# One tile in four of a row scatter moved from the pass of sums into the third edge pass

## The chip, the cores and the metric

The kernel runs on 1 core of a Trainium2 chip. The metric is the device time of one execution in microseconds, the median of several runs. The engines are TensorE (PE, with its weight loads PEld), VectorE (DVE), ScalarE (ACT), GpSimd (POOL) and SyncE (SP); 16 DMA engines move data for them. SP issues the plain DMAs (queue q1), POOL the indirect ones (queue q0), whose descriptors it makes itself.

## The reference

Four graph layers over 100000 nodes of 128 features and 25000 edges, sorted by target; each layer is added to its input and the rows are normalised:

```python
edge_index = jnp.stack([src, dst])
x = _layernorm(x + _L0_gnn_ref(x, ..., edge_index), axis=-1)   # max over the edges of a node
x = _layernorm(x + _L1_gnn_ref(x, edge_index, ...), axis=-1)   # softmax attention over the edges
x = _layernorm(x + _L2_gnn_ref(x, edge_index, ...), axis=-1)   # gated messages, summed at the source
x = _layernorm(x + _L3_gnn_ref(x, edge_index, ...), axis=-1)   # mean of the messages, then an MLP
```

In the second layer a node with edges gets a sum over them, and in the third the message of a node is read at the target and added up at the source:

```python
h = jnp.tanh(x @ W_sim + b_sim)
weights = jax.nn.sigmoid((h @ w_vec + b_vec)[:, 0])
row, col = (edge_index[0], edge_index[1])
msg = x[col] * weights[col][:, None]
readout = jax.ops.segment_sum(msg, row, num_segments=x.shape[0])
prompts = jax.nn.relu(readout @ W1 + b1) @ W2 + b2
return x + prompts
```

Call the nodes' rows behind the second layer x2.

## The kernel before, in words

Edges are handled in 49 groups of 512, each as K = 4 tiles of 128 edges. The kernel is a chain of passes, each a block of its own in which the five engines run their programs side by side; a pass begins when the one before has ended on all engines. First all nodes are taken through the layers as if they had no edges (`pass_nodes_a`, which writes the table of x2, `tables[1]`), then the edge passes correct the nodes that have some: `pass_l0`, `pass_l1_logits`, `pass_l1_softmax`, `pass_l1_sums`, `pass_l2`; then `pass_nodes_b` takes all nodes on, and `pass_l3` is the fourth edge pass.

Every pass is a software pipeline. A step handles one group in each of its stages, and a lag of n means the group that entered n steps ago. All five engines count one semaphore, `step_done`, up by one at the end of a step, and none enters a step before all five have ended the one before (`await_step`). So a step lasts as long as its last engine needs. Buffers are rings of four, the unrolled steps of a loop are u = 0 to 3. A `Tally` counts DMA completions of even and odd steps apart: POOL and SP wait at the end of a step for the DMAs that they issued in the step before.

The pass of sums (`pass_l1_sums`, names "l1c", lines 1655 to 1795): SP loads four blocks of 256 KB a step and stores two (the new rows d2 in the order of the edges, `dst2`, and zeros for a quarter of the readout, `clear_readout`). DVE weighs and scans the messages (L1732 to L1763), PE multiplies and turns (L1775 to L1789), ACT normalises the sums to d2 (L1708), five steps late. POOL puts the rows d2 into `tables[1]`, six steps late, with one indirect scatter per tile (L687): the row numbers stand in `put_now`, where rows that are not the last of their target have a number outside the table and are skipped. ACT copies these numbers a step ahead (`copy_next_indexes`, L741).

The third edge pass (`pass_l2`, names "l2", lines 1797 to 1937) walks the groups from the last to the first. SP loads the rows d2 of a group (`rows`) from `dst2` two steps ahead, and two rows of marks. DVE spreads each target's row over its edges (L1870, L1876) and finds edges of one source in a group (L1883, L1889), PE and ACT make the gate and the message (L1838 to L1849), PE adds up messages of one source (L1928). POOL adds the sums to `readout` with four indirect adding scatters a step, six steps late (L696). Two groups can hold the same source, so the adds of one step wait for those of the step before to land (L693). `tables[1]` is neither read nor written there; `pass_nodes_b` reads it next.

`pool_program` writes POOL's program for the edge passes. A step of it: wait for the step, issue the gathers, issue the scatters (with an add: only after the wait for the last ones), wait for the DMAs of the step before (L702, L703), count `step_done` (L707).

Of the kernel before, what the change touches and what calls it, by code (L numbers as in the profile page):

```python
# [42 lines left out]
P = 128  # L43
D = 128
K = 4
# [3 lines left out]
ALL = 5  # L49
# [65 lines left out]
def ramped(eng, body, groups, steps, first, last, scale=ALL):  # L115

    def within(t):
        return lambda lag: 0 <= t - lag < groups  # L120

    for t in range(first):
        body(t * scale, t % UNROLL, within(t))
    with eng.Fori(first * scale, (last - UNROLL) * scale + 1, UNROLL * scale) as i:
        for u in range(UNROLL):
            body(i + u * scale, u, lambda lag: True)
    for t in range(last, steps):
        body(t * scale, t % UNROLL, within(t))


def await_step(eng, due, step_done):


    eng.wait_ge(step_done, due + ALL)
# [6 lines left out]
def build(nc, v, out):  # L141
    N = v["x"].shape[0]
    GROUPS = v["dst_windows"].shape[0]
# [4 lines left out]
    with ctx:  # L148
# [6 lines left out]
        def pair(name):  # L155
            return [sem(f"{name}_even"), sem(f"{name}_odd")]

        sp_waited, pool_checked, act_waited, pe_entered = (
            sem(n) for n in ("sp_waited", "pool_checked", "act_waited", "pe_entered"))
# [13 lines left out]
        tables = [dram(f"state_{n}", (N, D)) for n in (1, 2, 3)]  # L173
# [83 lines left out]
        put_now = [sb(f"put_now{i}", [P, K], I32) for i in range(4)]  # L257
# [387 lines left out]
                stored.wait(sp, parity)  # L645

        def pool_program(pool, step_done, name, groups, gathers, scatter, steps, first_full, end_full, norms=0,
                         add_index=None):

            indexed = sem(f"{name}_index_copied")
            powered = sem(f"{name}_powered") if norms else None
            gathered = Tally(pair(f"{name}_gathered") if gathers else (), K * len(gathers))
            scattered = Tally(pair(f"{name}_scattered") if scatter else (), K if scatter else 0)
            at_lag, from_ring, to_table = scatter or (None, None, None)
            first_copies = [0]

            def copy_first_indexes(t, u):


                for n, (ring, table, index) in enumerate(gathers):
                    pool.tensor_copy(index_now[u % 4][:, n * K:(n + 1) * K],
                                     index[:, bass.ds((t + 2) * K, K)]).then_inc(indexed, 1)
                    first_copies[0] += 1

            def start_gathers(t, u):
                if isinstance(t, int) and not t + 2 < groups:
                    return
                for n, (ring, table, index) in enumerate(gathers):  # L670
                    for k in range(K):
                        at = n * K + k
                        pool.indirect_dma_start(  # L673
                            out=ring[(u + 2) % 4][:, k * P:(k + 1) * P], out_offset=None, in_=table,
                            in_offset=bass.IndirectOffsetOnAxis(ap=index_now[u % 4][:, at:at + 1],
                                                                axis=0)).then_inc(gathered.add(u % 2), 16)

            def body(t, u):
                await_step(pool, t * ALL, step_done)
                pool.sem_inc(pool_checked, 1)  # L680
                if norms:
                    ln_power(pool, norms * K, u).then_inc(powered, 1)
                start_gathers(t, u)
                if scatter and (not isinstance(t, int) or 0 <= t - at_lag < groups):
                    if add_index is None:
                        for k in range(K):
                            pool.indirect_dma_start(  # L687
                                out=to_table,
                                out_offset=bass.IndirectOffsetOnAxis(ap=put_now[u % 4][:, k:k + 1], axis=0),
                                in_=from_ring[(u - at_lag) % 4][:, k * P:(k + 1) * P], in_offset=None,  # L690
                                bounds_check=N - 1, oob_is_err=False).then_inc(scattered.add(u % 2), 16)
                    else:
                        scattered.wait(pool, (u - 1) % 2)  # L693
                        pool.sem_inc(pool_checked, 1)
                        for k in range(K):
                            pool.indirect_dma_start(  # L696
                                out=to_table,
                                out_offset=bass.IndirectOffsetOnAxis(
                                    ap=add_index[(u - at_lag) % 4][:, k:k + 1], axis=0),
                                in_=from_ring[(u - at_lag) % 4][:, k * P:(k + 1) * P], in_offset=None,  # L700
                                compute_op=ALU.add).then_inc(scattered.add(u % 2), 16)
                gathered.wait(pool, (u - 1) % 2)  # L702
                scattered.wait(pool, (u - 1) % 2)  # L703
                pool.sem_inc(pool_checked, 1)
                if norms:
                    pool.wait_ge(powered, t + 1)
                pool.sem_inc(step_done, 1)  # L707

            for t in (-2, -1, 0):
                copy_first_indexes(t, t)  # L710
            if first_copies[0]:
                pool.wait_ge(indexed, first_copies[0])
                pool.sem_inc(pool_checked, 1)
            start_gathers(-2, -2)
            start_gathers(-1, -1)
            gathered.wait(pool, 0)
            pool.sem_inc(step_done, 1)
            for t in range(first_full):
                body(t, t % UNROLL)
            with pool.Fori(first_full, end_full - UNROLL + 1, UNROLL) as i:  # L720
                gathered.enter(i, first_full)
                scattered.enter(i, first_full)
                for u in range(UNROLL):
                    body(i + u, u)
            trips = (end_full - first_full) // UNROLL
            gathered.leave(trips)
            scattered.leave(trips)
            for t in range(end_full, steps):
                body(t, t % UNROLL)
            scattered.wait(pool, 0)  # L730
            scattered.wait(pool, 1)

        def copy_next_indexes(act, t, u, groups, gathered_by=(), put=None, put_lag=0):

# [8 lines left out]
        def put_at_last(b):  # L743
            return put_last[:, bass.ds(b * K, K)]
# [907 lines left out]
                    dve.sem_inc(shares_done, 1)  # L1652


        def pass_l1_sums():


# [16 lines left out]
            with nc.Block() as block:  # L1674
# [6 lines left out]

                @block.gpsimd
                def _(pool):
                    pool_program(pool, step_done, "l1c", GROUPS, [], (6, d2, tables[1]), STEPS, *RANGE)

                @block.scalar
                def _(act):
# [111 lines left out]
        def pass_l2():  # L1799
# [16 lines left out]
            with nc.Block() as block:  # L1816
# [6 lines left out]
                @block.gpsimd  # L1823
                def _(pool):


                    pool_program(pool, step_done, "l2", GROUPS, [], (6, summed, readout),
                                 STEPS, *RANGE, add_index=add_now)

                @block.scalar  # L1830
                def _(act):
                    act.sem_inc(step_done, 1)

                    def body(t, u, on):
                        await_step(act, t, step_done)
                        if on(2):
                            act.wait_ge(hidden_out, t + ALL)
                            act.activation(hidden[u % 2][0:H, :], b_hidden[0:H, :], ACT.Tanh, bias=col["b_sim"][:])  # L1838
                        if on(4):
                            act.wait_ge(back_out, t + ALL)  # L1840
                            for k in range(K):
                                act.activation(tiles(msg[u % 2])[k], tiles(b_back)[k], ACT.Copy,
                                               scale=gate[(u - 1) % 2][:, k:k + 1])
                        if on(3):
                            act.wait_ge(gate_out, t + ALL)
                            act.activation(gate[u % 2][:], b_gate[:, 0:K], ACT.Sigmoid, bias=col["b_vec"][:])
                        if on(5):
                            act.wait_ge(sum_out, t + ALL)
                            act.activation(summed[(u - 5) % 4], b_sum[:], ACT.Copy).then_inc(step_done, 1)  # L1849
                        else:  # L1850
                            act.drain()
                            act.sem_inc(step_done, 1)

                    ramped(act, body, GROUPS, STEPS, *RANGE)

                @block.vector
                def _(dve):
# [347 lines left out]
```

## Time and profile before

| what | us |
|---|---|
| median of 3 runs (lowest, highest) | 4176.0 (4173.05, 4180.14) |
| the profiled execution, its own time | 4162.9 |
| its span, first to last instruction | 4161.1 |
| nodes a, 47 to 797 of the span | 750 |
| first edge pass, 797 to 1104 | 307 |
| logits, 1104 to 1390 | 286 |
| softmax, 1390 to 1462 | 72 |
| sums, 1462 to 1791 | 329 |
| third edge pass, 1791 to 2326 | 535 |
| nodes b, 2326 to 3482 | 1156 |
| fourth edge pass, 3482 to 4161 | 679 |

The borders of the passes are read off the timeline to a microsecond or two. Over the span PE is busy for 74%, DVE for 78%, ACT for 65% and POOL for 67%. A view of windows gives busy time by engine in a stretch, the granted clock of TensorE, the share of time that the DMA engines are busy and what they moved. A view of waits says which engine sat idle, at which of its lines, and whose instruction ended the idle time. POOLq is POOL's instruction queue, which can run ahead of the engine: the engine still works on an issue that the queue handed over earlier. The duration of a DMA_INDIRECT on POOL is the making of its descriptors; the data lands later.

### The profile page before, as it was taken

What the parts mean: (1) busy time and instruction counts of PE and PEld (TensorE: products, weight loads), DVE (VectorE), ACT (ScalarE), POOL (GpSimd) and SP (SyncE); (2) the same over time, 40 slices, a digit from 0 to 9 for tenths busy, and PEclk for the clock granted to TensorE, in tenths of its full rate; (3) what the DMA queues carried; (4) which work ended last, traced back from release to release, by engine and by line L of the source; (5) the groups of instructions that cost most, each with busy time, mean ns of one, the idle gap of its engine ahead of it and who ended that gap; (6) DMA issues with size and microseconds to landing.
All of it is one profiled execution on the core that took longest, in us unless ns stands there. A gap on an engine that the chain in (4) does not pass through costs nothing. (4 is left out here: it accounts for less than half of the span.)

```text
span 4161.1 us, 80143 instructions
## 1 busy us (share of the span) xinstructions
PE 3099.7 (74%) x17271; PEld 2140.3 (51%) x17271; DVE 3235.2 (78%) x13930; ACT 2688.3 (65%) x6780; POOL 2806.6 (67%) x3054
## 2 busy tenths in 40 slices
PE   3777777677488477757777588888888887698883
PEld 2777777444222144446666355555555555354442
DVE  6999999687444488756666499999989999598887
ACT  2999999766355344522222388888888887566664
POOL 3555555176777247746666488888888888567776
PEclk9999999898799789868888799999999999899997
DMA  4888888599688389745554455655555554555541
GB/s 143 293 292 294 291 294 292 203 316 310 202 291 274 116 283 297 252 112 102 109 102 77 110 189 196 200 194 198 199 192 194 198 199 149 163 160 148 151 143 43
DMA packets 577620, 829.26 MB, mean 199 GB/s; under 512 B 97371, under 2 KB 300425, under 8 KB 577494
## 3 DMA queue, kind: packets, MB, share of 16 engines
q1 hardware_dynamic: 499094, 716.87, 51.6%
q0 software_dynamic: 78400, 111.04, 11.0%
q8 instruction: 38, 0.62, 0.1%
q14 instruction: 88, 0.72, 0.1%
HBM read 445.33 MB, written 386.98 MB: 200 GB/s over the span
## 5 line engine op out<-in xcount | busy, mean ns | idle before, releaser
L580 PE MATMUL bank<-ident,arena 128*128 128x128 f32 (+1 forms) x4508 | 677.7, 294 | 735.5 <-POOLq L707 158.9
L580 PEld LDWEIGHTS bank<-ident,arena 128*128 128x128 f32 (+1 forms) x4508 | 517.0, 146 | 1014.2 <-issue 200.1
L687 POOL DMA_INDIRECT state<-arena,put_now x392 | 420.2, 1072 | 343.7 <-issue 118.5
L872 ACT ACTIVATE arena<-arena,na_shift,na_rstd 128x128 f32<-128x128 f32 x1274 | 510.1, 480 | 22.1 <-POOLq L850 11.6
L673 POOL DMA_INDIRECT arena<-state,index_now x392 | 415.5, 1060 | 152.8 <-issue 105.3
L1163 DVE BATCH_NORM_STATS2 bank<-arena 128x6 f32<-128x128 f32 x2352 | 502.1, 282 | 0.0
L845 POOL DMA_INDIRECT arena<-in_x_dram,index_now x392 | 372.2, 949 | 174.7 <-issue 95.1
L696 POOL DMA_INDIRECT readout<-arena,add_now x196 | 316.8, 1616 | 214.6 <-DMA readout<-arena,add_now 115.8
L1136 ACT ACTIVATE arena<-arena,shift,rstd 128x128 f32<-128x128 f32 x784 | 321.3, 485 | 0.0
L911 DVE BATCH_NORM_STATS2 na_stats<-arena 128x6 f32<-128x128 f32 x1568 | 320.7, 277 | 0.0
L1052 POOL TENSOR_TENSOR arena<-arena,n_beta 128x512 f32<-128x512 f32 x196 | 250.1, 1276 | 89.9 <-DVE rstd L1212 59.6
L588 PEld LDWEIGHTS bank<-w_upd,arena 128*128 128x128 f32 x1960 | 261.2, 194 | 15.0 <-issue 5.2
L687 POOL DMA_INDIRECT out_dram<-arena,put_now x196 | 218.6, 1115 | 73.8 <-issue 47.7
L1083 POOL TENSOR_TENSOR arena<-arena 128x512 f32<-128x512 f32 x196 | 248.4, 1268 | 29.1
L588 PE MATMUL bank<-w_upd,arena 128*128 128x128 f32 x1960 | 261.1, 276 | 0.0
L1244 PEld LDWEIGHTS bank<-w_W,arena 65*128 65x128 f32 x1568 | 207.1, 193 | 97.8 <-issue 95.9
L1123 ACT ACTIVATE arena<-arena,rstd 128x128 f32<-128x128 f32 x784 | 247.4, 386 | 0.1
L1114 ACT ACTIVATE arena<-bank 128x512 f32<-128x512 f32 x196 | 117.2, 598 | 191.2 <-PE bank L580 188.8
L1237 PE MATMUL bank<-arena,w_upd1x 128*128 128x512 f32 x392 | 222.9, 651 | 0.9 <-DVE rstd L1212 0.9
L1067 POOL DMA_INDIRECT arena<-readout,index_now x196 | 195.4, 997 | 40.9 <-POOL arena L1058 28.4
L1232 PE MATMUL bank<-arena,w_W 128*64 128x512 f32 x392 | 214.2, 629 | 0.0
L588 PEld LDWEIGHTS bank<-w_Wl,arena 128*128 128x128 f32 x1568 | 208.0, 193 | 7.9
(326 smaller groups left out, 8215.3 us busy)
## 6 DMA issues: line engine op xcount, KB each, us to landing
state<-arena SPq DMA_DIRECT2D x196, 512.0 KB
readout<-zeros SPq DMA_DIRECT2D x198, 256.0 KB, 6.0
arena<-in_x_dram SPq DMA_DIRECT2D x98, 512.0 KB, 4.9
arena<-readout SPq DMA_DIRECT2D x196, 256.0 KB
arena<-state SPq DMA_DIRECT2D x196, 256.0 KB
state<-arena SPq DMA_DIRECT2D x196, 256.0 KB, 3.0
out_dram<-arena SPq DMA_DIRECT2D x196, 256.0 KB, 3.0
arena<-goes_on SPq DMA_DIRECT2D x147, 256.0 KB, 3.9
```

What stands on the lines that cost most here:

```text
L580: last = pe.transpose(to[0:width, k * P:(k + 1) * P], of[:, k * width:(k + 1) * width], ident[:])
L588: last = pe.matmul(to[:, k * P:(k + 1) * P], turned[0:rows, k * P:(k + 1) * P], weight[:], start=False, stop=k == K - 1, skip_group_check= ...
L673: pool.indirect_dma_start(out=ring[(u + 2) % 4][:, k * P:(k + 1) * P], out_offset=None, in_=table, in_offset=bass.IndirectOffsetOnAxis(ap= ...
L687: pool.indirect_dma_start(out=to_table, out_offset=bass.IndirectOffsetOnAxis(ap=put_now[u % 4][:, k:k + 1], axis=0), in_=from_ring[(u - at ...
L696: pool.indirect_dma_start(out=to_table, out_offset=bass.IndirectOffsetOnAxis(ap=add_index[(u - at_lag) % 4][:, k:k + 1], axis=0), in_=from ...
L845: pool.indirect_dma_start(out=edge_rows_at[u][1][:, k * P:(k + 1) * P], out_offset=None, in_=v["x"], in_offset=bass.IndirectOffsetOnAxis(a ...
L872: return act.activation(tiles_of(to)[k], tiles_of(of)[k], ACT.Identity, bias=shifts[(u - 1) % 2][:, c:c + 1], scale=n_rstd[(u - 1) % 2][:, ...
L911: dve.bn_stats(n_stats[:, at * W + k, :], tile)
L1052: pool.tensor_tensor(x3b[(u - 8) % 4], x3[(u - 8) % 4], wide["beta"][:], ALU.add)
L1083: pool.tensor_tensor(y5[(u - 11) % 4], scaled_n, x3b[(u - 11) % 4], ALU.add).then_inc(step_done, 1)
L1136: last = act.activation(tiles(res[(u - 14) % 4])[k], tiles(y5[(u - 14) % 4])[k], ACT.Identity, bias=shift[:, k:k + 1], scale=rstd[(u - 1) ...
L1163: dve.bn_stats(stats_p[:, at * K + k, :], tile)
```

## The change

In the pass of sums POOL scatters tiles 0 to 2 of each group. Tile 3 is scattered in the third edge pass, from `rows`, in the step in which its group enters, ahead of the wait for the adds. It has semaphores of its own (`placed`). ACT copies the row numbers for it in the third edge pass, a step ahead, with POOL copying the first ones; ACT's loop there counts steps instead of fives for that.

```diff
         def pool_program(pool, step_done, name, groups, gathers, scatter, steps, first_full, end_full, norms=0,
-                         add_index=None):
+                         add_index=None, scatter_tiles=range(K), plain=None):
...
-            scattered = Tally(pair(f"{name}_scattered") if scatter else (), K if scatter else 0)
+            scattered = Tally(pair(f"{name}_scattered") if scatter else (), len(scatter_tiles) if scatter else 0)
+            plain_ring, plain_table, plain_tiles, first_put = plain or (None, None, (), None)
+            placed = Tally(pair(f"{name}_placed") if plain else (), len(plain_tiles))
...
                 start_gathers(t, u)
+                if plain and (not isinstance(t, int) or 0 <= t < groups):
+                    for k in plain_tiles:
+                        pool.indirect_dma_start(
+                            out=plain_table,
+                            out_offset=bass.IndirectOffsetOnAxis(ap=put_now[u % 4][:, k:k + 1], axis=0),
+                            in_=plain_ring[u % 4][:, k * P:(k + 1) * P], in_offset=None,
+                            bounds_check=N - 1, oob_is_err=False).then_inc(placed.add(u % 2), 16)
                 if scatter and (not isinstance(t, int) or 0 <= t - at_lag < groups):
                     if add_index is None:
-                        for k in range(K):
+                        for k in scatter_tiles:
...
                 gathered.wait(pool, (u - 1) % 2)
                 scattered.wait(pool, (u - 1) % 2)
+                placed.wait(pool, (u - 1) % 2)
...
+            if plain:
+                pool.tensor_copy(put_now[0][:], first_put).then_inc(indexed, 1)
+                first_copies[0] += 1
...
+        X2_NOW = K - 1
...
-                    pool_program(pool, step_done, "l1c", GROUPS, [], (6, d2, tables[1]), STEPS, *RANGE)
+                    pool_program(pool, step_done, "l1c", GROUPS, [], (6, d2, tables[1]), STEPS, *RANGE,
+                                 scatter_tiles=range(X2_NOW))
...
                     pool_program(pool, step_done, "l2", GROUPS, [], (6, summed, readout),
-                                 STEPS, *RANGE, add_index=add_now)
+                                 STEPS, *RANGE, add_index=add_now,
+                                 plain=(rows, tables[1], range(X2_NOW, K), put_at_last(GROUPS - 1)))
...
+                    def put_from_end(b):
+                        return put_at_last(GROUPS - 1 - b)
+
                     def body(t, u, on):
-                        await_step(act, t, step_done)
+                        due = t * ALL
+                        await_step(act, due, step_done)
+                        act.sem_inc(act_waited, 1)
+                        copy_next_indexes(act, t, u, GROUPS, put=put_from_end, put_lag=0)
                         if on(2):
-                            act.wait_ge(hidden_out, t + ALL)
+                            act.wait_ge(hidden_out, due + ALL)
...
-                    ramped(act, body, GROUPS, STEPS, *RANGE)
+                    ramped(act, body, GROUPS, STEPS, *RANGE, scale=1)
```

## Rows read from the trace of the kernel before

**Rows 1.** Windows: span, busy (count) by engine, PEclk, DMA share, GB/s

```profile
850.00:1060.00 210.00, 153.18 (x731) 96.77 (x729) 167.56 (x660) 143.18 (x366) 145.72 (x147) 0.91 0.94 313
...
1500.00:1740.00 240.00, 182.09 (x817) 107.57 (x817) 195.33 (x738) 118.36 (x312) 179.66 (x156) 0.92 0.91 291
...
1791.00:2326.00 535.00, 397.87 (x2450) 325.14 (x2450) 337.02 (x935) 126.88 (x345) 316.76 (x196) 0.83 0.49 96
```

**Rows 2.** Waits, 1500 to 1740: waiter <- releaser: us, times, longest

```profile
PE bank L1775 <- POOLq L707: 48.0, 21, 4.3
...
PE bank L1775 <- DVE l1c_shift L1763: 9.3, 8, 1.2
...
DVE arena L1732 <- PE bank L1789: 6.4, 10, 1.3
```

**Rows 3.** Lines, 1500 to 1740, POOL: busy us, mean ns | idle before

```profile
L687 POOL DMA_INDIRECT state<-arena,put_now x156 | 180.0, 1154 | 60.6 <-issue 53.4 <-POOLq L707 6.3 <-PE bank L1789 0.6
```

**Rows 4.** Timeline, DVE's first instruction of steps: start, us, instruction [idle before]

```profile
1492.35 0.69 DVE L1732 SCALAR_TENSOR_TENSOR arena<-arena 128x512 f32<-128x512 f32 x1
1497.79 0.69 DVE L1732 SCALAR_TENSOR_TENSOR arena<-arena 128x512 f32<-128x512 f32 x1
...
1745.23 0.69 DVE L1732 SCALAR_TENSOR_TENSOR arena<-arena 128x512 f32<-128x512 f32 x1 [0.74 <-POOLq L707]
...
1756.11 0.69 DVE L1732 SCALAR_TENSOR_TENSOR arena<-arena 128x512 f32<-128x512 f32 x1
```

**Rows 5.** Timeline of the pass of sums, 1571 to 1584, DVE and POOL

```profile
1571.69 0.69 DVE L1732 SCALAR_TENSOR_TENSOR arena<-arena 128x512 f32<-128x512 f32 x1 [1.70 <-POOLq L707]
...
1572.59 1.26 POOL L687 DMA_INDIRECT state<-arena,put_now  x1 [1.16 <-POOLq L707]
...
1573.82 1.28 DVE L1745 TENSOR_TENSOR_SCAN arena<-arena 128x512 f32<-128x512 f32 x1
...
1574.15 1.74 POOL L687 DMA_INDIRECT state<-arena,put_now  x1 [0.30 <-issue]
...
1576.19 0.98 POOL L687 DMA_INDIRECT state<-arena,put_now  x1 [0.31 <-issue]
...
1577.29 0.69 DVE L1732 SCALAR_TENSOR_TENSOR arena<-arena 128x512 f32<-128x512 f32 x1 [0.26 <-DVE l1c_shift L1763]
...
1577.48 1.36 POOL L687 DMA_INDIRECT state<-arena,put_now  x1 [0.30 <-issue]
...
1583.84 0.69 DVE L1732 SCALAR_TENSOR_TENSOR arena<-arena 128x512 f32<-128x512 f32 x1 [1.21 <-POOLq L707]
```

**Rows 6.** DMA queues, 1500 to 1740: packets, MB, share of 16 engines

```profile
q0 software_dynamic: 4933, 8.92, 9.7%
```

**Rows 7.** Timeline of the end of the pass of sums, POOL and DVE

```profile
1772.60 0.98 POOL L687 DMA_INDIRECT state<-arena,put_now  x1 [0.30 <-issue]
...
1775.09 0.16 DVE L1739 SCALAR_TENSOR_TENSOR gap<-gap 128x4 f32<-128x4 f32 x1 [3.13 <-POOLq L707]
...
1788.04 0.98 POOL L687 DMA_INDIRECT state<-arena,put_now  x1 [0.30 <-issue]
```

**Rows 8.** Timeline of the third edge pass, 1900 to 1906, POOL and DVE

```profile
1900.77 1.69 POOL L696 DMA_INDIRECT readout<-arena,add_now  x1 [0.30 <-issue]
...
1902.18 0.69 DVE L1889 SCALAR_TENSOR_TENSOR arena<-arena,earlier 128x512 f32<-128x512 f32 x1
...
1905.01 1.55 POOL L696 DMA_INDIRECT readout<-arena,add_now  x1 [2.55 <-DMA readout<-arena,add_now]
```

**Rows 9.** One line's instructions, whole span: ns min/median/max, first and last start

```profile
L696 POOL DMA_INDIRECT readout<-arena,add_now x196: 1546/1554/2421, 1833.5 to 2318.8; - x196
```

**Rows 10.** Lines, 1500 to 1740, ACT's copy of row numbers: busy us, mean ns

```profile
L741 ACT ACTIVATE put_now<-put_at_last 128x4 int32 (+1 forms) x39 | 8.0, 205 | 55.1 <-POOLq L707 42.3 <-DVE l1c_shift L1763 7.2 <-PE bank L1789 5.6
```

**Rows 11.** Waits, 1860 to 2280

```profile
ACT arena L1838 <- PE bank L1908: 104.6, 39, 5.0
```

**Rows 12.** Timeline of the start of the pass of logits, POOL's first index copies

```profile
1112.25 0.43 POOL L663 COPY index_now<-src_index 128x4 int32<-128x4 int32 x3 [8.86 <-POOLq L1274]
```

More of the change, by code:

```diff
@@ L722, in pool_program @@
                 scattered.enter(i, first_full)
+                placed.enter(i, first_full)
                 for u in range(UNROLL):
@@ L727, in pool_program @@
             scattered.leave(trips)
+            placed.leave(trips)
             for t in range(end_full, steps):
                 body(t, t % UNROLL)
-            scattered.wait(pool, 0)
-            scattered.wait(pool, 1)
+            for parity in range(2):
+                scattered.wait(pool, parity)
+                placed.wait(pool, parity)
         def copy_next_indexes(act, t, u, groups, gathered_by=(), put=None, put_lag=0):
@@ L1832, in _ @@
                     act.sem_inc(step_done, 1)
+                    def put_from_end(b):
+                        return put_at_last(GROUPS - 1 - b)
                     def body(t, u, on):
-                        await_step(act, t, step_done)
+                        due = t * ALL
+                        await_step(act, due, step_done)
+                        act.sem_inc(act_waited, 1)
+                        copy_next_indexes(act, t, u, GROUPS, put=put_from_end, put_lag=0)
                         if on(2):
-                            act.wait_ge(hidden_out, t + ALL)
+                            act.wait_ge(hidden_out, due + ALL)
                             act.activation(hidden[u % 2][0:H, :], b_hidden[0:H, :], ACT.Tanh, bias=col["b_sim"][:])
                         if on(4):
-                            act.wait_ge(back_out, t + ALL)
+                            act.wait_ge(back_out, due + ALL)
                             for k in range(K):
@@ L1844, in body @@
                         if on(3):
-                            act.wait_ge(gate_out, t + ALL)
+                            act.wait_ge(gate_out, due + ALL)
                             act.activation(gate[u % 2][:], b_gate[:, 0:K], ACT.Sigmoid, bias=col["b_vec"][:])
                         if on(5):
-                            act.wait_ge(sum_out, t + ALL)
+                            act.wait_ge(sum_out, due + ALL)
                             act.activation(summed[(u - 5) % 4], b_sum[:], ACT.Copy).then_inc(step_done, 1)
```

## The prediction

> **What bounds the kernel now.** The kernel is nine passes, one after the other, each closed before the next opens, so a change in two of them is costed in those two and the savings add. The table of stages comes first [rows 1]: in the steady part of the pass of sums the DMA engines are busy for 0.91 of the time and POOL for 179.7 of 240 us, and the third edge pass has much slack on everything but the chain described below. Within a pass all five engines meet at every step, so the next question is who arrives last. In the waits of the pass of sums [rows 2] TensorE's first product of a step is released 21 times by POOL's queue, 8 times by DVE's last instruction, and DVE is released 10 times by TensorE; no step is released by SP. POOL is the usual last, and it costs more than its busy time says: an issue takes 1.154 us and 0.30 of gap [rows 3], so four take 5.82 us of a step whose mean is 6.19: 40 steps lie between 1497.79 and 1745.23, 247.4 us [rows 4].
>
> Why POOL ends a step only now and then is read from one pair of steps [rows 5]. The step entered at 1571.69 has its fourth issue end at 1578.84, after the step is over, since the queue runs ahead of the engine. The next step, entered at 1577.29, can end only when that scatter has landed (the wait at L703), and it ends at 1583.84. With 0.06 us for the semaphore the landing took 4.94 us behind the end of the issue. The same difference, worked out for the 21 steps that POOL's queue ends [rows 2], lies between 4.5 and 5.9 us, about 5.0 in the middle. In the tail of the pass, with little other traffic, the last scatter of a group starts at 1772.60 and the step goes on at 1775.09 [rows 7], 1.5 us behind the issue's end. So the limit is a loop: four issues, then a landing that SP's transfers stretch.
>
> **The pass of sums, part by part.** Removed: one of four issues in each of 49 steps. What is late next is DVE. Its step from 1492.35 to 1497.79 is 5.44 us [rows 4], and so are the steps ahead of it in which nothing is scattered yet; DVE has no idle time in them. With three issues the engine is done early: the first starts 0.90 us behind the entry, the third starts at 4.50 and ends at 5.48 [rows 5]. Its landing comes at 5.48 + 5.0 = 10.5, and two DVE steps are 10.9. In the middle case the loop is hidden; a landing of 5.9 makes it 11.4, 5.7 a step. The 10 steps that TensorE ended [rows 2] come behind long ones, in which it stood idle for POOL; steps of 5.5 us don't leave it such a time, so I count none of them.
>
> How long landings get is a matter of the DMA engines. The scatter moved is a quarter of the software queue's 9.7% [rows 6], 2.4% of the time. Now a step has 0.91 x 6.19 = 5.63 us of DMA time, then 5.48: more than DVE's 5.44. In bytes it is 291 GB/s x 6.19 us = 1.80 MB, then 1.74 (57 KB less, 8.92 MB over 156). The first edge pass, with transfers of the same kinds and four scatters a step, held 313 GB/s at a share of 0.94 over 210 us [rows 1]. At its rate the step is 5.57 us, at its share 5.83; DVE alone gives the lower end, 5.44. I take **5.65 us**, nearer to the bytes, since the busy time per byte is not fixed (0.94 / 313 there against 0.91 / 291 here). The Trainium skill ("DMA: Bandwidth & Descriptors", Issuing engines are not separate DMA queues) says that DMAs of all issuers run on the same 16 DMA engines and interleave. The landing of 5 us here against 1.5 in the tail agrees; by that rule POOL's landing stays long while SP's six transfers are there, which is what rival A builds on.
>
> Steady part: the 40 steps of 247.4 us. At 5.65 they are 226, and I keep 2 us for hold-ups that have no cause in the step: 228, a gain of **19.4**.
>
> Tail: from 1756.11 [rows 4] POOL alone sets the pace to the last issue at 1788.04 [rows 7]. It still has six groups to issue then. With three each and no backlog the first starts 0.9 us behind the entry and the last 17 x 1.28 = 21.8 us later, at 1778.8, 9.2 us sooner. The first step of these takes DVE longer than three issues take POOL, which costs about 0.5 (an estimate from the 5.44 of a full step against 3.84): **8.7**. DVE's later steps are short, without scan and statistics.
>
> **The third edge pass, part by part.** Added on POOL: per step one plain scatter ahead of the wait for the last adds. The add issued at 1900.77 ends at 1902.46, the next step's first add starts at 1905.01, released by the landing [rows 8]: a gap of 2.55 us. The loop here is four adds and the landing of the fourth; POOL's queue has entered the step long before. The plain issue is queued behind the fourth add, so it starts 0.30 us after it, takes 0.98 and leaves the engine at 1.28 of 2.55 us. The next add needs the engine 0.30 us before its start, so 0.97 us is to spare. Cost **nothing**, covered by the landing; without that cover it would be 1.28 a step, 63 us over 49 steps. The longest delay of an issue in that pass is 2.421 against 1.546, 0.88 us [rows 9], still inside. Its packets come behind the add's, so the add lands first; its own landing is asked for at the end of the next step (the added wait), some 8 us after, with only POOL's count of the step queued behind it. As bounds I put 0 (a gain is excluded, nothing leaves that loop) and 0.2 us a step, and take 1 us for the pass: nearer to nothing, as no link of the loop is longer. In the first six steps no add is issued yet and the plain one is alone on POOL.
>
> Added on ACT: one copy of four columns, 0.205 us [rows 10], at the head of the step, where ACT waits 104.6 us over 39 steps, 2.7 each, for TensorE [rows 11]; behind it in ACT's queue stand only the tanh and what follows. Nothing. The waits of ACT count in the same units as before (due is 5t). The first index copy on POOL has its like at 0.43 us for three [rows 12] and lies beside SP's first loads. At the close, the last plain scatter is six steps old. SP's queue has the same transfers as before in both passes, and the passes that follow are untouched.
>
> **The sum:** 19.4 + 8.7 - 1 = 27 us. Against the profiled run's own 4162.9 us (span 4161.1 and 1.8 around it) that is 4136. The median of the runs shown is 13 us above it; 4176 - 27 = **4149 us**.
>
> **The rivals.**
> A, the landing loop holds. With shorter steps the DMA engines are fuller, and if the landing grows to 6.3 us the loop is (5.48 + 6.3 + 0.06) / 2 = 5.9 us a step. For it: 5.48 us of DMA time in a step of 5.65 is a share of 0.97, more than any stretch of [rows 1] holds. Against: the bytes. Steady gain 247.4 - 40 x 5.9 - 2 = 9.4, tail 8.7, less 1: 17, so **4159**.
> B, slower: the plain issue is held up by DVE in the third edge pass. For it: an issue that starts inside DVE's scan (1573.82 to 1575.10) takes 1.74 us and not 0.98 [rows 5], and at the time in question DVE runs four long instructions on end, the last from 1902.18 [rows 8]. If the issue waits for the whole row of four, up to 2.6 us, the next adds start 2.6 - 0.97 = 1.6 us late, 80 us over 49 steps, and the time is 4176 - 28 + 80 = **4228**. It starts to cost at a delay of 0.97 us and eats the gain at 1.5. Against: no add was held longer than 0.88, and the four end at 1902.87, just behind the plain's start. The Trainium skill ("SBUF — State Buffer", Who interferes with whom) has it that DVE with two SBUF inputs and a GpSimd instruction that reads SBUF exclude each other for a whole instruction. The 1.74 agrees; by that rule the wait is for one instruction, not for the row of them.
> C, nothing to see: the gain of the sums is given back, because the plain scatter's packets lengthen the adds' landing by about 0.6 us. Landing is in the loop at full price: 49 x 0.6 = 29, so 4176 - 28 + 29, **4177**. For it: the landing is the one thing in that loop that other traffic can stretch. Against: DMA is busy for 0.49 of that pass [rows 1], and the plain's packets are written when the add's are nearly through.
>
> **How the numbers follow.** Forecast 0.70 (4138 to 4155: 5.44 a step gives 27.8 + 8.7 = 37 us without any cost, 5.8 gives 13.4 + 8.7 - 1 = 21), A 0.15 (4155 to 4166), C 0.08, B 0.07. A measurement of this kernel can tell about 0.2%, 8 us. Faster by more: forecast and A, less 0.02 for noise at A's upper end, 0.83. Within it: C and those, 0.10. Slower: B, 0.07. The range takes in forecast and A: 4138 to 4166.
>
> **What would show it.** In the profile after, POOL should end few of the steps of sums, DVE's last instruction most, with steps of 5.5 to 5.8 us, a DMA share of 0.95 or more and a granted clock above the 0.92 of now; the pass should be shorter by about 28 us; in the third edge pass first adds of neighbouring steps should stand 9.8 us apart as now, with a plain issue of 0.98 to 1.8 us inside each gap. Wrong if POOL still ends most steps of sums (A), or if the distance of the first adds grows (B where the plain issue is long, C where it is short).

## The result, and the profile after

The changed kernel takes 4133.19 us (median of 4 runs, 4129.25 to 4137.31) where the kernel before, on the same chip, takes 4176.31 (4 runs, 4173.05 to 4180.14): a ratio of 0.9895 with a 95% interval of 0.9882 to 0.9908, 43 us less. The forecast was 4149, in a range from 4138 to 4166; the time lies 5 us below its lower end. The profiled execution took 4132.78 us, its span is 4131.0. (In the table of the stages before, the border of nodes b and the fourth edge pass belongs at 3561, SP's first load of that pass, and not at 3482; nothing rests on it.)

The pass of sums in the windows view of the changed kernel (from, to, length, busy us and count of PE, PEld, DVE, ACT, POOL, granted clock, DMA share, GB/s), which answers to the second line of [rows 1]:

```profile
1500.00:1700.00 200.00, 156.03 (x772) 96.31 (x771) 183.94 (x692) 110.52 (x294) 140.66 (x109) 1.00 0.99 317
```

DVE now works 184 us of 200 (before: 195 of 240), POOL 141 of 200 (before: 180 of 240), TensorE's granted clock is 1.00 (before: 0.92) and the DMA engines are busy for 0.99 of the time. Who ends the steps stands in the waits of the same stretch, which answer to [rows 2] (waiter <- releaser: us, times, longest), and below them POOL's scatters as in [rows 3] (busy us, mean ns, idle before):

```profile
PE bank L1795 <- DVE l1c_shift L1783: 43.6, 36, 1.4
...
ACT put_now L757 <- DVE l1c_shift L1783: 33.3, 36, 1.2
```

```profile
L696 POOL DMA_INDIRECT state<-arena,put_now x109 | 140.7, 1290 | 59.2 <-issue 40.8 <-DVE l1c_shift L1783 17.1 <-DMA state<-arena,put_now 1.2
```

All 36 steps of this stretch are released by DVE's last instruction, none by POOL's queue; behind it POOL's queue ends two, at 1701.00 and 1707.71. DVE's first instruction of a step, as in [rows 4] (start, us), shows the beat, and the last two scatters with what follows show the end of the pass, as in [rows 7]:

```profile
1497.61 0.69 DVE L1752 SCALAR_TENSOR_TENSOR arena<-arena 128x512 f32<-128x512 f32 x1
...
1607.55 0.69 DVE L1752 SCALAR_TENSOR_TENSOR arena<-arena 128x512 f32<-128x512 f32 x1
1613.15 0.69 DVE L1752 SCALAR_TENSOR_TENSOR arena<-arena 128x512 f32<-128x512 f32 x1 [0.26 <-DVE l1c_shift L1783]
1618.64 0.69 DVE L1752 SCALAR_TENSOR_TENSOR arena<-arena 128x512 f32<-128x512 f32 x1
1624.08 0.69 DVE L1752 SCALAR_TENSOR_TENSOR arena<-arena 128x512 f32<-128x512 f32 x1
...
1719.08 0.69 DVE L1752 SCALAR_TENSOR_TENSOR arena<-arena 128x512 f32<-128x512 f32 x1
...
1729.97 0.69 DVE L1752 SCALAR_TENSOR_TENSOR arena<-arena 128x512 f32<-128x512 f32 x1
```

```profile
1751.81 0.98 POOL L696 DMA_INDIRECT state<-arena,put_now  x1 [0.30 <-PEq L1813]
1753.10 0.98 POOL L696 DMA_INDIRECT state<-arena,put_now  x1 [0.30 <-issue]
...
1758.98 0.93 SPq L609 DMA_DIRECT2D arena<-dst_state  x2
```

Steps take 5.44 us, one in four (at the turn of the loop) 5.60 with 5.49 behind it, 5.49 on average. The 40 steps from 1497.61 to 1719.08 take 221.5 us, where they took 247.4: ten times 21.97 for four steps, and 1.8 of hold-ups near their end, most of it in the step that POOL's queue ends at 1707.71. From 1729.97 to the last issue at 1753.10 are 23.1 us (before 31.9), and from there to SP's first load of the next pass 5.88.

In the third edge pass the plain scatter (L688) lies between the last add of a step and the first of the next (timeline of POOL, as in [rows 8]):

```profile
1830.82 1.72 POOL L705 DMA_INDIRECT readout<-arena,add_now  x1 [0.30 <-issue]
1832.85 1.03 POOL L688 DMA_INDIRECT state<-arena,put_now  x1 [0.30 <-issue]
1835.22 1.55 POOL L705 DMA_INDIRECT readout<-arena,add_now  x1 [1.35 <-DMA readout<-arena,add_now]
```

The gap between the adds is 2.68 us here against 2.55 in [rows 8], and at its end POOL still waits for the landing.

### The profile page after: what moved, and what is told of

Read it like the earlier page. It is cut to its first block and busy times, and to the rows that moved or that the text cites. A ratio compares the mean times of both kernels' runs of the same rounds, so it can differ in the third digit from the quotient of the medians.

```text
span 4131.0 us, 80332 instructions
## 1 busy us (share of the span) xinstructions
PE 3086.7 (75%) x17271; PEld 2135.1 (52%) x17271; DVE 3235.6 (78%) x13930; ACT 2695.4 (65%) x6828; POOL 2822.8 (68%) x3055
## 5 line engine op out<-in xcount | busy, mean ns | idle before, releaser
L696 POOL DMA_INDIRECT state<-arena,put_now x343 | 380.9, 1111 | 345.9 <-DVE l1c_shift L1783 125.5
L1955 PE MATMUL bank<-arena 128*128 128x128 f32 x1568 | 209.8, 299 | 6.1 <-SPq L637 6.1
```

The costliest lines, as they stand in the source:

```text
L696: pool.indirect_dma_start(out=to_table, out_offset=bass.IndirectOffsetOnAxis(ap=put_now[u % 4][:, k:k + 1], axis=0), in_=from_ring[(u - at ...
```

## Experiments

The ratios below are to the kernel before, run beside each kernel on the same chip; its median was 4169.6 us beside base_again, after_again, sums_only and l2_only, 4180.7 beside issue_only, more_zeros and tail_four and 4170.1 beside the last three, so ratios are compared and not times. The theory is the forecast's: the step of before is four issues and a landing that traffic stretches, and without the fourth it is left to DVE. Its rivals: POOL's engine alone, or the DMA engines' throughput. Stages are read from each profile as above: **steady** is DVE's 40 steps, **tail** from there (two steps on) to the start of the last scatter, **border** from that to SP's first load of the third edge pass, **adds** from the first to the last add.

| kernel | ratio (95% interval) | steady | tail | border | adds |
|---|---|---|---|---|---|
| before, first profile | | 247.4 | 31.9 | 9.69 | 485.3 |
| base_again | 0.9999 (0.9989 to 1.0008) | 251.3 | 31.9 | 9.69 | 487.8 |
| after, first profile | 0.9895 (0.9882 to 0.9908) | 221.5 | 23.1 | 5.88 | 495.7 |
| after_again | 0.9902 (0.9887 to 0.9917) | 220.5 | 23.1 | 5.88 | 489.5 |
| sums_only | 0.9897 (0.9882 to 0.9912) | 220.1 | 23.1 | 5.88 | 486.0 |
| l2_only | 1.0000 (0.9991 to 1.0010) | 251.6 | 31.9 | 9.69 | 489.9 |
| issue_only | 1.0001 (0.9991 to 1.0010) | 251.5 | 32.0 | 9.69 | 489.6 |
| more_zeros | 0.9900 (0.9884 to 0.9917) | 224.4 | 23.2 | 5.89 | 492.3 |
| tail_four | 0.9917 (0.9901 to 0.9934) | 222.5 | 32.0 | 6.67 | 489.8 |
| zeros_earlier | 1.0000 (0.9990 to 1.0009) | 244.2 | 32.0 | 9.69 | 488.3 |
| short_loads | 0.9945 (0.9929 to 0.9961) | 226.4 | 31.9 | 9.68 | 488.5 |
| two_tiles | 0.9984 (0.9974 to 0.9993) | 219.2 | 18.2 | 11.80 | 516.7 |

**Both kernels once more, and each half of the change alone.** base_again and after_again are the two kernels unchanged. sums_only is the kernel before with tile 3 left out, l2_only the changed kernel with all four tiles in the pass of sums too:

```diff
 # sums_only, from before
-                        for k in range(K):
+                        for k in scatter_tiles:
...
-pool_program(pool, step_done, "l1c", GROUPS, [], (6, d2, tables[1]), STEPS, *RANGE)
+pool_program(pool, step_done, "l1c", GROUPS, [], (6, d2, tables[1]), STEPS, *RANGE,
+             scatter_tiles=range(K - 1))
 # l2_only, from after
-             scatter_tiles=range(X2_NOW))
+             scatter_tiles=range(K))
```

> The kernel before once more, for a second profile of it. The first profile read 4162.9 us where the timed runs had a median of 4176. Theory 1: the profile was a chance low one, a second profile reads near 4175 and the extra 13 us sit in the pass of sums, in steps that POOL's landing wait ends (first to last scatter there longer than the 295 us of the first profile). Theory 2: profiled executions are always that much shorter for this kernel; the second profile reads 4163 again.

> The changed kernel once more, for a second profile. Both theories: 4133 us timed, ratio 0.9895; profile 4131 to 4137, steps of sums at 5.44 us, first adds of the third edge pass 10.1 us apart.

> The removal alone: tile 3 of each group is not scattered at all, so the rows of those targets in x2's table stay without their edges; the third edge pass is that of before. Theory 1 (the third edge pass pays about 0.2 us a step for the moved scatter, some 8 to 10 us in all): ratio 0.987, 4123 us. Theory 2 (the moved scatter is free there): the same time as the changed kernel, 4133 us, ratio 0.9895.

> The addition alone: the pass of sums scatters all four tiles as before, and tile 3 is scattered a second time in the third edge pass. Theory 1 (0.2 us a step paid there): 4184 us, ratio 1.002. Theory 2 (free there): 4176 us, ratio 1.000. If it were faster than before, part of the gain would come from the third edge pass.

The second profile of the kernel before took 4168 us, between the two values expected: it is 5 us longer than the first, and 4 of them lie in the steady part of the sums. That of the changed kernel, at 4124.5, is below what I expected. Leaving the tile out gives the whole gain (0.9897 against 0.9902), and the moved scatter alone shows no cost in the times (1.0000, no more than 0.1% either way, some 4 us). Between base_again and after_again, profiled side by side, the span falls by 43.6 us: steady 30.8, tail 8.8, border 3.8, together 43.4. The other passes change by up to 6 us each (the logits, which the change doesn't touch, are 6 us shorter, the third edge pass 4 us longer), and sum to 0.2.

**issue_only: the issue without the data.**

```diff
 # from before; nowhere holds a row number outside the table
-                                out_offset=bass.IndirectOffsetOnAxis(ap=put_now[u % 4][:, k:k + 1], axis=0),
+                                out_offset=bass.IndirectOffsetOnAxis(
+                                    ap=skip_last if skip_last is not None and k == K - 1
+                                    else put_now[u % 4][:, k:k + 1], axis=0),
...
-                    pool_program(pool, step_done, "l1c", GROUPS, [], (6, d2, tables[1]), STEPS, *RANGE)
+                    pool_program(pool, step_done, "l1c", GROUPS, [], (6, d2, tables[1]), STEPS, *RANGE,
+                                 skip_last=nowhere[:])
```

> The kernel before, but the fourth scatter of each step of the pass of sums is issued with an index outside the table, so that POOL spends its issue and nothing of that tile is written (the fourth tile of x2 is left out of the output). Theory 1 (the step of before is set by POOL's issues plus a landing stretched by the traffic): with a quarter of the scatter's bytes gone and the landing asked for being the third tile's, the steady part falls from 251 us to 221 to 235 and the tail, which four issues pace, stays at 32; time 4140 to 4155. Rival (POOL's engine alone: four issues with their gaps, and what holds them up on the engine): the steady part stays at 245 to 252 and the time within 8 us of before, about 4165. The border from the last issue to SP's first load of the third edge pass: 9.7 us if it goes with four issues in a step, 5.9 if it goes with bytes.

The rival's numbers came true, 251.5 us and no gain. The line of the empty issues and the wait for POOL's queue in the pass of sums of issue_only, 1500 to 1700, and then one step from its timeline:

```profile
L688 POOL DMA_INDIRECT state<-arena,nowhere x32 | 33.9, 1060 | 9.7 <-issue 8.5 <-DMA state<-arena,nowhere 0.9 <-PE bank L1794 0.3
```

```profile
PE bank L1780 <- POOLq L710: 40.5, 17, 5.6
```

```profile
1564.71 1.20 POOL L688 DMA_INDIRECT state<-arena,nowhere  x1 [0.30 <-issue]
...
1571.16 0.69 DVE L1737 SCALAR_TENSOR_TENSOR arena<-arena 128x512 f32<-128x512 f32 x1 [1.46 <-POOLq L710]
```

An issue that writes no row takes POOL 1.06 us, as the others do, and its completion still comes 5.19 us behind its end (1565.91 to 1571.16, less 0.06). Over the 22 steps that POOL ends in this profile the middle value is 5.12, over the 23 of base_again 5.19. So the landing does not go with the bytes of the tile, and my expectation failed where it let the step wait for the third tile's landing alone: the empty issue is waited for as long as a full one. What a tile costs is one more issue at the end of the row. Whether the 5.2 us behind it are POOL's own or come from other traffic, this kernel leaves open.

**zeros_earlier and short_loads: the same four issues, less traffic.** In the first SP's zeros are written in another pass; in the second three of its loads fill one partition of 128.

```diff
 # zeros_earlier, from before: l0 and l1c
-[(8, d1t, from_end(load_turned(dst1_turned))), clear_readout(0)], STEPS, *RANGE)
+[(8, d1t, from_end(load_turned(dst1_turned))), clear_readout(0), clear_readout(3)], STEPS, *RANGE)
-[(6, d2, load_edges(dst2)), clear_readout(3)], STEPS, *RANGE)
+[(6, d2, load_edges(dst2))], STEPS, *RANGE)
 # short_loads, from before: share_edge, share_own and goes_on in the loop of l1c
-                return lambda buf, b: (buf, shares[n][bass.ds(b, 1), :].to_broadcast([P, G]))
+                return one_row_in_loop(shares[n], lambda buf, b: (buf, shares[n][bass.ds(b, 1), :].to_broadcast([P, G])))
...
+            def one_row_in_loop(table, load):
+                return lambda buf, b: (load(buf, b) if isinstance(b, int)
+                                       else (buf[0:1, :], table[bass.ds(b, 1), :]))
...
```

> The kernel before, but SP's 256 KB of zeros a step are written in the first edge pass, not in the pass of sums; the four scatters of sums stay. Theory 1 (the landing that ends the steps of sums is stretched by SP's traffic): 1.55 MB a step and not 1.80, so the landing's median falls from 5.2 us to 3.8 to 4.6 and the steady part of the sums from 251 us to 232 to 242. Rival (the landing does not go with the traffic): landing at 5.0 or more, steady part 245 to 252. The first edge pass gets longer by up to 40 us if the DMA engines limit it, so the stages are read and not the whole time: 4155 to 4215.

> The kernel before, but in the loop of the pass of sums the three loads of broadcast rows (share_edge, share_own, goes_on) fill one partition of 128, so 1.04 MB a step move and not 1.80, with the same number of issues on SP and the same work on every engine (the other partitions keep the rows of the first groups, so x2 and all behind it are wrong from there). Theory 1: with nearly half the traffic gone the landing's median falls below 3.5 us and the step is left to POOL's four issues, 5.8 us, or less: steady part 226 to 236 us, time 4145 to 4160. Rival (the landing has its length from POOL's queue, not from traffic): landing at 4.8 or more, steady part 245 to 252, time within 8 us of before.

Windows of the pass of sums, first of base_again, then zeros_earlier, then short_loads (columns as above):

```profile
1500.00:1700.00 200.00, 148.38 (x666) 87.23 (x665) 160.49 (x607) 96.03 (x255) 146.07 (x128) 0.93 0.91 288
```

```profile
1500.00:1700.00 200.00, 152.54 (x695) 90.17 (x694) 166.43 (x629) 100.07 (x264) 150.46 (x133) 0.94 0.85 254
```

```profile
1500.00:1700.00 200.00, 156.82 (x752) 94.93 (x753) 180.30 (x679) 107.56 (x287) 153.41 (x143) 0.98 0.60 190
```

Without the zeros the landing's middle value over the 18 steps that POOL ends is 5.02 us and the steady part 244.2, 7 us less: the rival's landing came true, its steady part not quite, and theory 1's neither. The first edge pass, which now writes those zeros, is 4 to 7 us longer than in the other profiles, so the time is the same. Without most of the loads the steady part is 226.4 with all four scatters in it. The waits of short_loads in that stretch, and one of the steps that POOL ends there:

```profile
PE bank L1780 <- DVE l1c_shift L1768: 35.6, 30, 1.3
...
PE bank L1780 <- POOLq L707: 7.9, 4, 2.7
```

```profile
1687.09 0.98 POOL L687 DMA_INDIRECT state<-arena,put_now  x1 [0.30 <-issue]
...
1690.95 0.69 DVE L1737 SCALAR_TENSOR_TENSOR arena<-arena 128x512 f32<-128x512 f32 x1 [0.38 <-POOLq L707]
```

The landing is 2.82 us there (1688.07 to 1690.95, less 0.06), and POOL ends 4 steps and not 18. Two others of the 4 are longer: 5.06 us to the step that enters at 1507.5, where the stretch begins, and 5.41 to the one at 1657.4, beside a gap of 3.0 us between two of POOL's issues, as base_again and issue_only have near that place. Elsewhere in the loop the trace has POOL's wait over at most 2.9 us behind the issue's end. So four issues do fit into DVE's step when the landing is short: POOL then runs without a break, 4.27 us of issues and four gaps of 0.30, 5.47 a step. Theory 1 holds in its main point: SP's traffic stretches the landing. Taking 0.76 MB of loads from a step did much and taking 0.25 MB of zeros little; which of the two counts for more at the same bytes no run shows. The Trainium skill ("DMA: Bandwidth & Descriptors", Latency and other measured facts) says that the access latency of the memory is the greater part of a DMA's fixed cost and grows tenfold at high load. issue_only and short_loads agree with the direction: the wait is there without data, and 5.2 us at 288 GB/s against 2.82 at 190. No run here tells the memory's latency from a queue in the DMA engines.

**more_zeros: are the DMA engines a limit of the changed kernel?**

```diff
 # from after; unread = dram("unread", (N, D))
-[(6, d2, load_edges(dst2)), clear_readout(3)], STEPS, *RANGE)
+[(6, d2, load_edges(dst2)), clear_readout(3),
+ (0, [zeros[:]] * 4, lambda buf, b: (buf, group_rows(unread, b)))], STEPS, *RANGE)
```

> The changed kernel with one more transfer of 256 KB a step in the pass of sums, SP's zeros written a second time into a table that nothing reads. If the DMA engines' share of 0.99 at 317 GB/s in the steps of 5.51 us is their limit, a step of 1.99 MB takes 6.25 us: the steady part goes from 221 to 248 to 252 us, the time from 4128 to 4156 to 4165. Rival (the share counts engines that wait, and DVE's 5.44 us alone sets the step): GB/s rise to 360 and the steady part stays below 226, the time below 4138.

```profile
1500.00:1700.00 200.00, 154.70 (x761) 94.97 (x759) 182.55 (x689) 109.09 (x291) 140.56 (x109) 1.00 1.03 363
```

The rival holds: the same engines move 363 GB/s where they were "busy for 0.99" at 317 (the window is that of more_zeros). DVE still releases 31 steps of the stretch, with most of them at 5.44, and SP, which waits for its transfers, 5:

```profile
PE bank L1797 <- DVE l1c_shift L1785: 37.5, 31, 1.4
PE bank L1797 <- SPq L638: 7.5, 5, 1.8
```

The steady part is 4 us longer, the ratio the same. A share of 0.99 was thus no limit here. Nor was 313 GB/s, which the forecast took from the first edge pass: with the zeros of zeros_earlier added, that pass holds 354 and is 4 to 7 us longer in all. Its window in zeros_earlier, from 850 to 1060:

```profile
850.00:1060.00 210.00, 153.27 (x722) 97.13 (x721) 166.02 (x649) 141.34 (x363) 143.48 (x145) 0.90 1.01 354
```

**tail_four: the end of the pass by itself.**

```diff
 # from sums_only
-for k in scatter_tiles:
+for k in (scatter_tiles if not isinstance(t, int) or t < 44 else range(K)):
```

> The kernel before with the fourth tile of x2 left out in the pass of sums (it is left out of the output) except in the last steps, from the 45th on, where all four are issued. Theory: the gain has two separate parts, the steady part set by DVE and the tail set by POOL's number of issues. The steady part is as with three (220 to 222 us), the tail as with four (31 to 32), and the time 9 to 13 us above that of three scatters throughout, 4137 to 4142. The border is 9.7 if it goes with the issues of the last steps, 5.9 if with those of the loop. Rival (the tail is short only because the queue comes to it without a backlog): the tail is 24 to 27 us.

The theory holds: steady 222.5 as with three scatters, tail 32.0 as with four. The ratio is 0.9917, where more_zeros, with the changed kernel's tail, has 0.9900 beside it and the changed kernel 0.9902: 6 to 7 us by ratios whose intervals overlap, a little under the 9 to 13; the stages of the profile give 9 us of tail and 0.8 of border. The border is 6.67, neither of the two values.

**two_tiles: where the cover in the third edge pass ends.**

```diff
 # from after
-X2_NOW = K - 1
+X2_NOW = K - 2
```

> The changed kernel with two tiles of four moved and not one. In the pass of sums the steady part stays at 220 to 222 us (DVE's 5.44 a step), the tail is 5 to 8 us shorter than with three, the border as with three or shorter. In the third edge pass two plain issues take 0.30 + 0.98 + 0.30 + 0.98 = 2.56 us of a gap of 2.5 to 2.7 between the last add of a step and the first of the next, and the add's own 0.30 comes on top: if POOL's engine is then the link, 0.18 to 0.31 us a step, 9 to 15 us for the pass, and the time is 1 to 10 us above that with one tile. Rival (the landing still covers them): the pass of adds is as with one, and the time 5 to 8 us below it.

POOL in the third edge pass of two_tiles:

```profile
1850.19 1.73 POOL L705 DMA_INDIRECT readout<-arena,add_now  x1 [0.30 <-issue]
1852.23 1.23 POOL L688 DMA_INDIRECT state<-arena,put_now  x1 [0.30 <-issue]
1853.76 1.01 POOL L688 DMA_INDIRECT state<-arena,put_now  x1 [0.30 <-DMA readout<-arena,add_now]
1855.07 1.58 POOL L705 DMA_INDIRECT readout<-arena,add_now  x1 [0.30 <-issue]
```

The landing now falls inside the plain issues: it ends 48 of the adds' waits in after_again (68.2 us), and in two_tiles 4 (9.8 us), so POOL's engine is the link, as the expectation had it. The price is higher than the 9 to 15 us expected: the adds grow by 27.2, 0.57 a step. Of that about 0.27 is the gap, as expected, and 0.30 the adds themselves: these two lines, of after_again and two_tiles (1800 to 2280 and 1800 to 2300), have them at 1631 and 1706 ns.

```profile
L705 POOL DMA_INDIRECT readout<-arena,add_now x191 | 311.4, 1631 | 111.8 <-DMA readout<-arena,add_now 68.2 <-issue 42.4 <-SPq L637 0.6
```

```profile
L705 POOL DMA_INDIRECT readout<-arena,add_now x188 | 320.7, 1706 | 66.0 <-issue 53.1 <-DMA readout<-arena,add_now 9.8 <-SPq L637 1.5
```

In the pass of sums the second tile gives 1.3 us of steady part and 5.0 of tail, and the border, which I expected as with one tile or shorter, takes 5.9 back. With what the start of the third edge pass takes longer (4.0), the time is 34 us above that with one tile by the ratios, where I expected 1 to 10. One tile is better than none and than two.

## Where the forecast was right, and where it failed

**The bound of before** was read rightly: four issues and a landing that SP's transfers stretch. sums_only and issue_only show that the fourth issue is what the step waited for, short_loads that it costs little when the landing is short. What the text didn't know is that the length of the landing is independent of the tile's own data (issue_only).

**The steady part** is where the forecast failed, at the step that takes DMA time for a limit: "5.63 us of DMA time, then 5.48: more than DVE's 5.44", and from it 5.65 us a step between 5.57 and 5.83. DVE alone gives the answer, 5.44 with a turn of the loop in every fourth step, 5.49 on average. The rate of the first edge pass, 313 GB/s, was what that pass asked for and not what the engines can do: zeros_earlier moved 354 in that pass, and more_zeros 363 in the pass of sums with most steps at the same beat. The Trainium skill ("DMA: Bandwidth & Descriptors", Measured (HBM→SBUF, 128 partitions, SWDGE, issued from GpSimd)) has 425 GB/s for a load of 16 MB on one core; no stretch of these runs shows that much, but by that figure too 313 is no ceiling. The term was 40 times 0.16 us too long, 6.4 us; the 2 us for hold-ups were about right (228 forecast, 221.5 in the profile). This alone does not carry the time out of the range, whose lower end has DVE's 5.44 in it: that end was too high because of the next point and of the border.

**The profile that the sum was made against** was a short one in that very stretch: 247.4 us, where base_again, l2_only and issue_only have 251.3 to 251.6. That is 4 us of gain that its rows couldn't show.

**The tail** was forecast as 8.7 and is 8.8. tail_four confirms its cause, the number of issues there.

**The border** was not in the sum: I had taken the pass to end with its last issue, which put at nothing, without a reason, a term that is 3.8 us shorter in every profile with three scatters. The rows of the line that closes the pass show what it is. All engines but POOL are done; POOL's queue waits for the last scatters to land and then executes a DRAIN (durations in ns, shortest, median, longest; start), first of before, then of after, tail_four and two_tiles:

```profile
L1674 POOLq DRAIN  x1: 6915/6915/6915, 1790.6 to 1790.6; - x1
```

```profile
L1693 POOLq DRAIN  x1: 2995/2995/2995, 1755.7 to 1755.7; - x1
```

```profile
L1674 POOLq DRAIN  x1: 3893/3893/3893, 1768.9 to 1768.9; - x1
```

```profile
L1693 POOLq DRAIN  x1: 8058/8058/8058, 1751.3 to 1751.3; - x1
```

SP's first load comes 0.24 us behind the DRAIN's end in each, and the DMA engines are idle meanwhile. So the borders of 9.69, 5.88, 6.67 and 11.80 us differ by the DRAIN, and in two_tiles by a longer last landing too. It has 6.92 us in all six profiles with 196 issues in the pass, issue_only, zeros_earlier and short_loads among them, so it goes with neither the bytes nor the traffic. With 158 issues it is 3.89, with 147 3.00, but with 98 8.06: what sets its length is open. At the end of the third edge pass it is 4.62 us before and 3.97 after, 0.65 more that the sum lacked.

**The third edge pass** shows no cost in the times (l2_only, within 4 us), where I took 1 us. The profiles don't quite agree: from SP's first load to the end of the DRAIN the pass takes 533.5 to 536.3 us in the four with one plain scatter a step and 529.2 to 533.9 in the seven without, so a few us may be there. First adds of neighbouring steps, which the forecast wanted 9.8 us apart, stand at 9.79 before and at 9.99 and 9.86 after (the middle value of each profile). The plain issue took 0.98 to 1.64 us in the changed kernel's first profile, 1.03 in the middle, within the foreseen 0.98 to 1.8, and the step behind the change (that the spare 0.97 us holds one issue) is tested by two_tiles, where a second one overdraws it. ACT's copy and the first index copy show no cost in the times either.

Together: 27 us forecast, and 6.5 + 4 + 3.8 + 0.65 that it lacked, make 42 of the 43 measured; the interval of the ratio is 5 us wide either way.

**The rivals.** A (the landing holds the steps at 5.9) is refuted: in the first profile of the changed kernel POOL ends two steps, at 1701.00 and 1707.71, and DVE nearly all others. C is refuted by l2_only. B needed a plain issue held up by more than 0.97 us; in the changed kernel's two profiles the longest was held up by 0.66 (1.64 against 0.98). In two_tiles the price begins because two issues outlast the landing, not because DVE holds one for its row of four, so B's mechanism is not shown there either; whether the wait for one DVE instruction makes the longer issues no run isolated. Of the signs named, DVE as the last of most steps, the share above 0.95 and a clock above 0.92 came as written; steps are 5.44 to 5.6, at the edge of "5.5 to 5.8", and the pass is some 39 us shorter between the first two profiles (25.9 steady, 8.8 tail, 3.8 border), not 28.

## What to carry to other kernels

When a wait is taken off a step, look for the next engine in the steps that never had that wait, and take their length (here DVE's 5.44 us) as the forecast; a DMA share near 1 is a reason for a rival, and no term of the sum, until a run has shown that more bytes lengthen the step. A scatter whose landing is waited for cost its issue and a landing that other traffic lengthens, hardly its bytes, so moving it into a pass where POOL waits for another landing was nearly free while its issue was shorter than that wait, and stopped being so when it wasn't. Profile a kernel twice before summing stages: one stretch differed by 4 us between two profiles of the same code. And give the border of a pass a row of its own: look at what the queues execute between the last issue and the next pass's first load.

## What the runs showed of the hardware

The completion of an indirect scatter that wrote no row came 5.12 us behind the end of its issue, as long as with data (5.19), at 277 and 288 GB/s in all, and a full one's 2.82 us in a step at 190 GB/s. The DMA engines' share was 0.99 at 317 GB/s and 1.03 at 363, with most steps of the same length. The border of two passes took 5.88 us after one program and 9.69 after another, the same to 0.01 us in each profile of a kind; the difference is a DRAIN on POOL's queue of 3.00 us after 147 issues in the pass and of 6.92 after 196, with the same 6.92 where a quarter of them wrote no row.
